# The order of a long kernel's first transfers, and where the later weights are issued

### Which function is being tuned?

```python
x = x + _L0_xattn_ref(_layernorm(x, axis=-1), ctx_1024, mask_BxS2_bf1, ...)
x = x + _L0_attn_ref(_layernorm(x, axis=-1), ...)
x = x + _L0_ffn_ref(_layernorm(x, axis=-1), ...)
x = x + _L1_xattn_ref(_layernorm(x, axis=-1), ctx_1024, ctx_1024, ...)
...
x = x + _L3_ffn_ref(_layernorm(x, axis=-1), ...)
```

### What was edited?

The constants are loaded first, then the first stage's loads in the order in which its setup reads them, then the tokens, and then the first tile's context rows. The second stage's weights follow the context rows. The weights of the other ten stages and the ten clears are issued when SyncE comes to the second stage. Engines begin as soon as the constants and their stage's weights are there; VectorE waits for the tokens at the end of the setup. SyncE no longer waits for any stage's weights.

```diff
+    def issue_loads(self, sp, stages):
+        for n, dst, src in self.loads:
+            if n in stages:
+                sp.dma_start(dst[(slice(None),) * len(dst.shape)], src).then_inc(self.weights[n], 16)
...
-    for name, dst in (("wqT", a["wqT"]), ("wkT", a["wkT"]), ("wvT", a["wvT"]), ("wo", a["wo"]), ("cols", a["cols"]),
+    for name, dst in (("lnc_b", cb_row), ("lnc_s", cs_row)):
+        k.loads.append((k.stage_no, dst, k.dram["L0_xattn_" + name].partition_broadcast(P)))
+    k.loads.append((k.stage_no, last_rows, k.dram["ctx_last"]))
+    for name, dst in (("wkT", a["wkT"]), ("wvT", a["wvT"]), ("wo", a["wo"]), ("wqT", a["wqT"]), ("cols", a["cols"]),
                       ("mask", mask)):
         k.loads.append((k.stage_no, dst, k.dram["L0_xattn_" + name]))
-    k.loads.append((k.stage_no, last_rows, k.dram["ctx_last"]))
-    for name, dst in (("lno_s", a["xs_row"]), ("lno_b", a["xb_row"]), ("lnc_s", cs_row), ("lnc_b", cb_row)):
+    for name, dst in (("lno_s", a["xs_row"]), ("lno_b", a["xb_row"])):
...
         for b in range(NB):
             sp.dma_start(a["slots"][:, b, :], k.dram["ctx_rows"][0, b]).then_inc(loaded[b].sem, 16)
+        k.issue_loads(sp, (1,))
         sp.wait_ge(staged.sem, staged.at(1))
...
         dve.wait_ge(staged.sem, staged.at(1))
+        dve.wait_ge(k.x_in, 16)
         plan.run(dve, one)
...
         def start(eng):
-            eng.wait_ge(x_in, 32)
+            eng.wait_ge(const_in, 16)
             eng.wait_ge(primed, 1)
...
             for n, st in enumerate(stages):
-                if counts[n]:
+                if n == 1 and which == "sync":
+                    k.issue_loads(eng, range(2, len(stages)))
+                    clear_expert_rows(eng)
+                if counts[n] and which != "sync":
                     eng.wait_ge(weights[n], counts[n])
...
-            sp.dma_start(k.X[:, 0:TILES, :], dram["x"]).then_inc(x_in, 16)
-            sp.dma_start(k.const[:, :], dram["const"]).then_inc(x_in, 16)
-            for n, dst, src in k.loads:
-                shape = dst.shape
-                sp.dma_start(dst[(slice(None),) * len(shape)], src).then_inc(weights[n], 16)
-            for n in range(10):
-                sp.dma_start(...)   # the clears, now in clear_expert_rows
-            start(sp)
+            sp.dma_start(k.const[:, :], dram["const"]).then_inc(const_in, 16)
+            k.issue_loads(sp, (0,))
+            sp.dma_start(k.X[:, 0:TILES, :], dram["x"]).then_inc(x_in, 16)
+            sp.wait_ge(primed, 1)
             run(sp, "sync")
```

More of the change, by code:

```diff
@@ L3705, in perceiver @@
                                               "L3_xattn_wv", "L3_xattn_bv", None, None, False, shared))
-        weights = [ctx.enter_context(nc.semaphore(f"weights_in_{n}")) for n in range(len(stages))]
-        x_in = ctx.enter_context(nc.semaphore("x_in"))
+        weights = k.weights = [ctx.enter_context(nc.semaphore(f"weights_in_{n}")) for n in range(len(stages))]
+        x_in = k.x_in = ctx.enter_context(nc.semaphore("x_in"))
+        const_in = ctx.enter_context(nc.semaphore("const_in"))
         primed = ctx.enter_context(nc.semaphore("primed"))
@@ L3725, in run, with clear_expert_rows @@
                 eng.wait_ge(stage_done, ENGINES * (n + 1))
-        @block.sync
-        def _(sp):
-            sp.dma_start(k.X[:, 0:TILES, :], dram["x"]).then_inc(x_in, 16)
-            sp.dma_start(k.const[:, :], dram["const"]).then_inc(x_in, 16)
-            for n, dst, src in k.loads:
-                shape = dst.shape
-                sp.dma_start(dst[(slice(None),) * len(shape)], src).then_inc(weights[n], 16)
+        def clear_expert_rows(sp):
             for n in range(10):
@@ L3736, in _ @@
                              dram["ctx4"][TILES, :, 0:1024]).then_inc(k.rows_cleared, 16)
-            start(sp)
+        @block.sync
+        def _(sp):
+            sp.dma_start(k.const[:, :], dram["const"]).then_inc(const_in, 16)
+            k.issue_loads(sp, (0,))
+            sp.dma_start(k.X[:, 0:TILES, :], dram["x"]).then_inc(x_in, 16)
+            sp.wait_ge(primed, 1)
             run(sp, "sync")
```

### Where does the old version spend its time?

The page is one execution under the profiler, slowest core; times in us unless marked ns, Lnnn a source line. Parts: engine busy times, 40 slices in busy tenths (PEclk is TensorE's granted clock), DMA queues, the critical chain, the costliest instruction groups (busy, mean ns, idle before and its releaser), DMA issues.

```text
span 5215.6 us, 141331 instructions
## 1 busy us (share of the span) xinstructions
PE 4631.6 (89%) x50169; PEld 3668.8 (70%) x50169; DVE 3166.8 (61%) x9513; ACT 2151.2 (41%) x5339; POOL 1853.0 (36%) x2796
## 2 busy tenths in 40 slices
PE   4999999989989999895929999777899998988999
PEld 3777777779957777674627777665577777875776
DVE  3777777756646666554425666685566657874443
ACT  1444444422224444341214555342255554553333
POOL 2555555521013333344143344791034434430000
PEclk8999999999989999996968999898899998988999
DMA  6000000000001010000220111001211100005666
GB/s 204 18 17 18 18 18 18 18 3 1 2 13 34 28 32 28 1 0 25 66 64 30 32 32 33 1 0 49 61 32 34 32 25 1 0 0 122 143 144 133
DMA packets 112438, 199.72 MB, mean 38 GB/s; under 512 B 13315, under 2 KB 54659, under 8 KB 111259
## 3 DMA queue, kind: packets, MB, share of 16 engines
q1 hardware_dynamic: 108147, 188.67, 13.9%
q0 software_dynamic: 4096, 8.40, 0.6%
HBM read 183.29 MB, written 18.97 MB: 39 GB/s over the span
## 4 chain that ended last, share of the span: by engine, by line
PE 74%; DVE 9%; issue 6%; ACT 4%; POOL 3%; SPq 1%; DMA 1%; another core or an unknown queue 1%; POOLq 1%; DVEq 0%; ACTq 0%
PE psum_banks L555 6%; PE psum_banks L3089 6%; PE psum_banks L3098 5%; PE psum_banks L560 5%; PE psum_banks L620 4%; PE psum_banks L664 4%; PE psum_banks L671 3%; PE psum_banks L1637 3%; PE psum_banks L624 3%; PE psum_banks L1672 2%; PE psum_banks L2117 2%; PE psum_banks L2784 2%; PE psum_banks L1613 2%; ACT scratch L1755 1%; PE psum_banks L2104 1%
## 5 line engine op out<-in xcount | busy, mean ns | idle before, releaser
L787 DVE TENSOR_REDUCE scratch<-psum_banks 128x2 f32<-128x514 f32 x768 | 531.4, 692 | 410.0 <-PE psum_banks L555 406.0
L706 ACT ACTIVATE scratch<-psum_banks 128x512 f32<-128x512 f32 x768 | 458.5, 597 | 490.3 <-PE psum_banks L565 485.0
L560 PE MATMUL psum_banks<-scratch 32*128 32x128 f32 x6144 | 638.5, 309 | 8.2 <-ACT scratch L706 6.1
L555 PE MATMUL psum_banks<-scratch 32*128 32x257 f32 x3072 | 575.4, 440 | 50.3 <-DVE scratch L788 50.2
L560 PEld LDWEIGHTS psum_banks<-scratch 32*128 32x128 f32 x6144 | 475.7, 185 | 17.3 <-ACT scratch L706 8.6
L555 PEld LDWEIGHTS psum_banks<-scratch 32*128 32x128 f32 x3072 | 254.7, 188 | 272.1 <-issue 175.4
L3098 PEld LDWEIGHTS psum_banks<-w_L_ffn_down,scratch 128*128 128x128 f32 (+1 forms) x2560 | 335.3, 193 | 156.3 <-issue 127.3
L3089 PE MATMUL psum_banks<-scratch,w_L_ffn_up 128*128 128x512 f32 (+1 forms) x752 | 381.1, 602 | 8.4 <-DVE scratch L3276 8.4
L3276 DVE TENSOR_TENSOR scratch<-scratch 128x512 f32<-128x512 f32 x304 | 210.3, 692 | 268.4 <-ACT scratch L3142 233.9
L3142 ACT ACTIVATE scratch<-psum_banks 128x512 f32<-128x512 f32 x320 | 190.7, 597 | 430.1 <-PE psum_banks L3089 430.0
L565 PE MATMUL psum_banks<-shift_T,own_batch 32*128 32x128 bf16 x3072 | 350.9, 214 | 0.0
(11 more groups left out here) (496 smaller groups left out, 12244.0 us busy)
## 6 DMA issues: line engine op xcount, KB each, us to landing
scratch<-route_T SPq DMA_DIRECT2D x136, 512.0 KB, 7.5
scratch<-in_ctx SPq DMA_DIRECT2D x99, 514.0 KB
scratch<-in_ctx_rows SPq DMA_DIRECT2D x130, 128.0 KB, 2.1
scratch<-route_T SPq DMA_DIRECT2D x8, 1024.0 KB, 9.1
expert_rows<-in_ctx SPq DMA_DIRECT2D x10, 512.0 KB, 17.4
scratch<-expert_rows SPq DMA_DIRECT2D x16, 192.0 KB, 2.7
expert_out<-scratch SPq DMA_DIRECT2D x16, 192.0 KB, 2.1
w_L_ffn_up<-in_L_ffn_up SPq DMA_DIRECT2D x1, 2992.0 KB
```

The costliest lines, as they stand in the source:

```text
L555: return pe.matmul(S[:, g % 2, :], qbd[q, t.odd, (s // 2) * P:(s // 2 + 1) * P], kT_of[q, t.odd, s // 2, :], start=True, stop=True)
L560: return pe.matmul(W[:, g % 2, c * P:(c + 1) * P], kT_of[q, t.odd, b, c * P:(c + 1) * P], qbd[q, t.odd, b * P:(b + 1) * P], start=True, st ...
L706: act.activation(pT[:, b % 2, 2 * h:2 * h + 2].rearrange("p t c q -> p t (c q)"), W, ACT.Exp).then_inc(exp_ready.sem, 1)
L787: dve.tensor_reduce(parts[:, r.t.odd, 2 * h:2 * h + 2, 0, b], S, X_AXIS, ALU.max, negate=True)
```

### What were the times without the change?

| What | Before |
|---|---|
| Median time of 3 runs | 5199.73 us |
| The profiled execution's span | 5215.6 us |
| PE busy | 4631.6 us, 89% |
| DVE busy | 3166.8 us, 61% |
| ACT busy | 2151.2 us, 41% |
| POOL busy | 1853.0 us, 36% |
| Mean DMA rate over the span | 38 GB/s |
| DMA rate in the first of 40 slices | 204 GB/s, 0.6 busy; 0.1 or less in the next ten |
| Largest loads of the start | tokens 2,048 KB, constants 1,064.5 KB, four weights of the first stage 512 KB each |
| The moved clears | ten of 512 KB each |

### What happened to the run time?

Change in run time: -0.52%.

The changed kernel takes 5173.02 us (median of 5 runs, 5168.97 to 5177.53) against 5199.73 us before: 26.7 us or 0.5% less, a ratio of 0.9948 with a 95% interval of 0.9937 to 0.9959.

The account below looks back on a forecast made before the run. The prediction took the DMA queue, not an engine, to bound the first stage's start. Terms of 6 and 20 us summed to 26 us, up to 5 more or less for the half clock: 5199.7 to 5173 us, between 5163 and 5184.

Parts of the forecast that it names:

- The whole 20 us goes.: First stage, after the setup: context rows issued right behind the tokens land near 25, removing VectorE's 20.03 us wait.
- The tokens behind the setup's loads: 6 us, and the setup starts at about 13.: First stage's start: tokens no longer ahead of the last load the setup awaits; setup starts at about 13, not 19.29.
- Up to 5 us more or less for the half clock.: Around 60 to 80 us: TensorE idles less, so the granted half clock may shift the sum by up to 5 us.
- the sum: Whole kernel: 6 us from the setup's earlier start plus 20 us from the context rows' wait, 26 us saved.
- The store gets a free queue.: First stage: the store of the last values, before issued behind the later loads' traffic, gets a free queue; no size given.
- I expect no new wait: Second stage: the moved 15 MB add no wait, as few transfers are issued there and its own weights load earlier.
- The strongest way to the other side: Second stage: moved burst delays instruction loads or SBUF accesses, losing 30 of 50 us; time about 5204; chance of slower 0.02.

### Why was the prediction right, and where its terms were off?

The main cause of the 26.7 us is the place of the first tile's context rows in the one queue that all loads share. Before, the rows were issued at 63.61 us, behind all later weights and ten clears, and VectorE stood idle for 20.03 us until they landed. With the four rows issued ahead of those loads, the loads' order as before and nothing moved to the second stage, that wait was gone, the first stage ended 17.6 us earlier, and the kernel took 5181.75 us against 5197.56 us. It was not the full 20 us because the setup ran 2.6 us longer in that trace, 40.4 us from its first statistics to those of the tokens instead of 37.8 us. At the first statistics of the context rows the rows' place gives 17.6 us, the later loads' move 3.7 us more (64.55 to 60.89) and the new order of the first loads 4.9 us more (60.89 to 55.98). Each of these steps is read from one trace of each kernel; by the times the four kernels with the rows ahead have intervals that overlap, so the times alone don't establish the two smaller steps.

**"The whole 20 us goes."** Held. After the change VectorE reaches the context rows at 55.98 us without a wait. With the first loads put back in their old order and the rest of the change kept, the kernel took 5180.42 us against 5198.9 us before, and the wait was gone there too. The change of the first loads' order alone gave 5195.88 us, a ratio of 0.9995 (0.9986 to 1.0005), with a wait of 21.76 us.

The Trainium skill's page "DMA: Bandwidth & Descriptors", section "Queues, rings and completion order", says that descriptors are consumed in ring order on each DMA engine. The traces agree: the rows issued at 63.61 behind the traffic were waited for until 82.11, those issued at 10.61, with a median of 9.1 us to landing, were there before they were needed at 55.98.

**"The tokens behind the setup's loads: 6 us, and the setup starts at about 13."** Too large as a term. The setup starts at 14.73 instead of 19.29, which is 4.56 us. I divided the tokens' 2.1 MB by the mean rate of the first 20 us, 302 GB/s. That mean holds the queue's start, 216 GB/s in the first 5 us, which stays. At the 405 and 413 GB/s of the next two windows of 5 us the tokens would be about 5.1 us, an estimate. The setup's start gained less than that. From 5 to 10 us the queue moved 255 to 273 GB/s in the three kernels with the new order of the first loads and 405 to 416 GB/s in the three with the old one; the prediction had no such loss, and no run shows its cause.

**"Up to 5 us more or less for the half clock."** This is where the sum was made whole, by luck more than by forecast. From the setup's start to the tokens' statistics the chain takes 51.05 - 14.73 = 36.32 us instead of 57.06 - 19.29 = 37.77 us. The 1.45 us come from TensorE: the setup's last group of 8 matmuls takes 3.70 us instead of 5.40 us, while its first group takes 3.77 instead of 3.53 us. Before, the last group ran from 48.30 to 53.70 us, with the granted clock at 0.95 from 45 to 50 and at 0.71 from 50 to 55 us, falling from the upper of its two levels (2.4 GHz) to the lower (1.2 GHz) behind a stretch in which TensorE had waited 2.46 us for VectorE. After, it ran from 43.98 to 47.68 us behind the same wait, with the clock at 1.00 up to 50 us. Why it fell in one and not in the other is not shown; the group took 5.40 us again with the first loads' order alone changed, and 3.70 us in the three other kernels. So 4.56 + 1.45 + 20.03 = 26.04 us, beside 26.13 us measured at the first statistics. The half clock from 60 to 80 us, which the term named, fell mostly into the wait and gave nothing back: the first tile begins at half clock in both kernels, granted 0.50 from 80 to 95 us and 1.00 from 100 us before, 0.50 from 55 to 65 us and 1.00 from 70 us after, and from the first statistics to the last read-back it is 985.14 us before and 984.59 us after.

**"The store gets a free queue."** It does, 3.9 us from issue to landing instead of 15.8 us, and this is worth almost nothing. With the later loads put back in front of the store it took 19.8 us, and the copy that waits for it came 25.1 us after the first statistics of the context rows instead of 24.6 us.

**"I expect no new wait" in the second stage.** Held. The moved loads came to 17.90 MB between 1060 and 1130 us, more than the 15 MB I had put down, and TensorE did 183 and 202 matmuls in two 20 us windows beside them and 183 and 201 without. The strongest way to the other side, that the moved loads would cost 30 us there, did not come: from the first stage's last read-back to the fourth stage's first load it is 452.33 us after and 453.55 us before.

What the prediction did not have is a gain from the move of the later loads to the second stage once the rows are ahead. With the rows ahead and the first loads' new order, but the later loads still in the first stage, the kernel took 5180.62 us against 5198.9 us, and the first statistics came at 60.34 instead of 55.98. Of these 4.4 us, 3.9 are two matmul groups of the setup that took 3.59 and 5.97 us instead of 1.96 and 3.68 us. The same groups were slow (3.59 and 6.11 us) with the rows alone ahead, and quick (1.96 and 3.68 us) in the two kernels in which the traffic ran with the rows behind it. So the traffic beside the setup doesn't suffice as an explanation. With one trace of each kernel it is not shown either that the two groups are slow in every execution of those kernels. The cause stays open, and with it how much the move of the later loads is worth.

### What carries over to other kernels?

Look for what the first useful work reads, and for the place of that transfer in its queue: a queue that is 0.9 busy hides a wait that a reordering of four small transfers removes. Two gains in one chain are worth their sum only where neither ends in the other's wait; here the earlier setup was worth 3.0 us alone and 4.9 us once the rows had come, by the traces. A large transfer that isn't needed soon can go under a stage that issues few of its own, after a look at that stage's pace.

### What did the runs show of the hardware?

TensorE's granted clock in the profile's windows does not show every slow stretch. In each of the six kernels the setup's first group of 32 matmuls takes 3.53 to 3.78 us and the same group run again later takes 2.06 us, and the granted clock reads 1.00 beside both. In four of them the next group, of 16 matmuls, already takes 1.96 to 2.10 us. In the two with the context rows ahead of running traffic it takes 3.59 us, and from that group on TensorE does 6 to 9 matmuls in each us until about 12 us after its first matmul and 10 or 11 in the two us behind that, busy without a gap and with the granted clock at 1.00 throughout. Whether the clock or something else held it is not settled.

The Trainium skill's page "TensorE: Matmul & The Clock Gate", section "Seeing it yourself", warns that clock events in the trace have been seen to be unreliable. These windows agree so far that the granted clock there can't tell a group of 3.78 us from one of 2.06 us.
